# A GRU run in parallel over its chunks on eight Trainium2 cores: a rough projection ahead of the fine passes and the exact one beside them

## The chip, the cores and the metric

One program runs on the eight cores of a Trainium2 chip, four to a die. The metric is the device time of the slowest core in microseconds. Each core has TensorE (PE: products), VectorE (DVE), ScalarE (ACT), GpSimd (POOL), and SyncE (SP), which here only starts transfers. Two per cent is what a comparison of two kernels must exceed to count.

## The reference

For x of shape (2, 1024, 256) the reference computes

```python
def step(h, xt):                         # GRU, 1024 steps in a row
    gi = sigmoid(concat([xt, h]) @ W + W_b)
    r, u = gi[:, :256], gi[:, 256:]
    c = tanh(concat([xt, r * h]) @ U + U_b)
    return u * h + (1.0 - u) * c
x = x + attention(gru(x, cond))          # 16 heads, 4 key groups, ALiBi, causal
x = x + experts(haar(x, cond))           # two of eight experts per token
```

with all weights given as inputs. The change touches the GRU alone.

## The kernel before

Four cores share a batch row. Each computes the whole GRU of its row (`gru_phase`) and then a quarter of the attention and the experts. The 1024 positions are 64 chunks of 16 steps (`CHUNKS`, `STEPS`), all chunks side by side as columns, the 256 features as two tiles of 128 partitions. Numbers enter TensorE as a high fp16 part and a low remainder (`w_hi`, `w_lo`; `xT_hi`, `xT_lo`; `xp_hi`, `xp_lo`), with weights scaled by 64.

*Projection.* `xp` = x times the input weights plus bias, in 12 units (`units`) of 128 outputs by half the steps, six products of 128x512 each (high times high, low times high, high times low, two feature tiles each), L1096 to L1109. ScalarE reads a unit from its bank as `xp_hi`, VectorE as `xp_lo`.

*Fine passes.* The state at every chunk's start is unknown, so it is approached by iteration. For three passes (`PASSES`) the positions are 128 half chunks of 8 steps (`FINE`). Each step does gate products with `w_hi`, sigmoids (ScalarE), `fine_rh` and `fine_uh` (VectorE), candidate products, tanh, `fine_t`. The state is fp16 in the first two passes and fp32 in the third, which ScalarE stores as fp16 `path`. Between passes a scan along the half chunks (`follow`) gives the new starts. Inputs enter the sums as products of `xp_hi` with the identity, and products with zeros (`add_zeros`, `keep_warm`) fill waits of TensorE.

*Evaluation and linear passes.* `evaluate` computes the gates at the stored path with both parts of weights and inputs, four steps at a time. Two `linear_pass`es of 16 steps correct the path by a linearised recurrence. If the remainder is too large, `until_settled` runs exact passes, otherwise none. Then the attention begins.

The order is written out by hand: each engine runs its own program, with counting semaphores between them. Beside the passes ScalarE prepares weights of later stages from a generator (`preparation`), one instruction per step. POOL rotates the query weights (`rotation`) and makes low parts (`wkv_lo`, `wq_lo`, L490) and, in the first linear pass, `hist_hi` and the position rows of `q_a`. Transfers are started by SP in one list, and by ScalarE for the input weights.

## Time and profile before

| | us |
|---|---|
| three runs: median, lowest, highest | 306.81, 301.21, 307.71 |
| the profiled execution, own time | 300.37 |
| its span, slowest core (eight cores: 293.9 to 298.3) | 298.3 |
| busy PE, DVE, ACT, POOL | 242.0, 211.6, 172.9, 109.1 |
| mean granted TensorE clock by core | 0.948 to 0.960 |

The profile is one execution, seen on its slowest core; times inside count from the first instruction. The execution's own time is 2.1 us over the span. The granted clock is a share of TensorE's full 2.4 GHz. A product's duration reaches beyond the start of the next one, so I count products by the distance of their starts. The idle time of an engine and what ended it stand in brackets.

### The profile page before, as it was taken

How to read it: one execution, taken by the hardware profiler on the slowest of the kernel's cores; microseconds unless marked ns; L12 is line 12 of the kernel's file. 1: busy time of each engine (PE TensorE's matmuls, PEld its weight loads, DVE VectorE, ACT ScalarE, POOL GpSimd, SP SyncE). 2: the span in 40 equal slices, each digit the busy share in tenths (PEclk: the TensorE clock that was granted, in tenths of full speed). 3: DMA queues.
4: the chain of work that ended last, by engine and by line, in shares of the span. 5: the costliest groups of instructions: out<-in, count | busy, mean ns of one | idle time of the engine just before them, and what ended most of it. 6: DMA issues, size and time to landing. Idle time of an engine off the chain costs nothing. (4 is left out here: it accounts for less than half of the span.)

```text
span 298.3 us, 6947 instructions; the slowest of 8 cores (293.9 to 298.3 us)
## 1 busy us (share of the span) xinstructions
PE 242.0 (81%) x2695; PEld 169.2 (57%) x2695; DVE 211.6 (71%) x555; ACT 172.9 (58%) x412; POOL 109.1 (37%) x184
## 2 busy tenths in 40 slices
PE   0769878888777799989889982969977997979886
PEld 0624356776656688677767771544633443534775
DVE  3276744667898889996777762398699896965664
ACT  1726556666655666745566221344884985969431
POOL 1568500010300000043336550012566799778300
PEclk9968999999999999999999998695988997999999
DMA  3997000000000000000000000000000000000001
GB/s 124 268 312 199 3 1 3 2 3 0 2 0 3 2 1 2 0 3 2 2 2 2 2 3 8 5 0 0 2 0 0 1 2 0 0 2 1 3 0 37
DMA packets 7644, 7.50 MB, mean 25 GB/s; under 512 B 2358, under 2 KB 6134, under 8 KB 7606
## 3 DMA queue, kind: packets, MB, share of 16 engines
q1 hardware_dynamic: 6768, 6.20, 7.1%
q10 hardware_dynamic: 838, 0.79, 1.0%
q8 instruction: 24, 0.39, 0.6%
q14 instruction: 14, 0.11, 0.1%
HBM read 6.73 MB, written 0.26 MB: 23 GB/s over the span
## 5 line engine op out<-in xcount | busy, mean ns | idle before, releaser
L1531 POOL TENSOR_TENSOR probs_lo<-probs,probs_hi 128x512 f16<-128x512 f32 (+3 forms) x48 | 43.6, 917 | 42.3 <-ACT probs_hi L1591 41.8
L1658 DVE TENSOR_REDUCE peak<-att_bank 128x1 f32<-128x512 f32 (+3 forms) x48 | 25.6, 547 | 9.1 <-PE att_bank L1828 7.9
L1590 ACT ACTIVATE probs<-att_bank 128x512 f32<-128x512 f32 (+3 forms) x48 | 23.7, 494 | 12.4 <-PE att_bank L1855 9.4
L687 ACT ACTIVATE off<-gru_bank 128x128 f16<-128x128 f32 x32 | 8.9, 278 | 26.6 <-PE gru_bank L1289 24.3
L1591 ACT ACTIVATE probs_hi<-att_bank 128x512 f16<-128x512 f32 (+3 forms) x48 | 23.6, 492 | 0.0
L1825 PE MATMUL att_bank<-k_a,q_a 67*128 67x512 f16 (+3 forms) x48 | 16.8, 364 | 5.7 <-DVE peak L1658 4.8
L1685 DVE RECIPROCAL share<-prob_sums 128x128 f32<-128x128 f32 x16 | 14.7, 937 | 6.0 <-ACT prob_sums L1573 5.9
L1852 PE MATMUL att_bank<-q_a,k_a 97*128 97x512 f16 (+3 forms) x48 | 16.6, 345 | 2.2 <-ACT q_a L1563 1.5
L949 DVE SCALAR_TENSOR_TENSOR off_rh<-gru_bank,by_r 128x128 f16<-128x128 f32 x32 | 9.3, 291 | 11.8 <-PE gru_bank L1129 11.8
L1873 PE MATMUL att_bank<-probs_hi,v_hi 128*128 128x512 f16 (+3 forms) x48 | 16.9, 352 | 0.8 <-POOL probs_lo L1531 0.8
L1091 PE MATMUL gru_bank<-v_hi 128*64 128x256 f16 x80 | 11.5, 300 | 7.3 <-DMA xT<-in_xT 7.3
L1149 PE MATMUL gru_bank<-fine_rh,w_hi 128*128 128x128 f16 x92 | 9.1, 222 | 9.4 <-DVE fine_rh L858 4.2
L1873 PE MATMUL att_bank<-probs_hi,v_lo 128*128 128x512 f16 (+3 forms) x48 | 16.7, 347 | 0.0
L1853 PE MATMUL att_bank<-q_b,k_b 128*128 128x512 f16 (+3 forms) x48 | 16.5, 343 | 0.0
L1141 PE MATMUL gru_bank<-xp_hi,ident 128*128 128x256 f16 x72 | 14.9, 272 | 1.7 <-DVE xp_lo L756 1.7
L1873 PE MATMUL att_bank<-probs_lo,v_hi 128*128 128x512 f16 (+3 forms) x48 | 16.2, 338 | 0.0
L506 POOL MEMSET miss_sq<- 128x256 f32 x1 | 0.3, 317 | 40.3 <-DVE off_r L951 40.3
L1149 PE MATMUL gru_bank<-fine_t,w_hi 128*128 128x128 f16 x168 | 13.0, 220 | 2.2 <-DVE fine_t L774 0.9
L564 ACT ACTIVATE xp_hi<-gru_bank,scaled_bias 128x512 f16<-128x512 f32 x12 | 8.1, 686 | 10.9 <-PE gru_bank L1109 10.9
L1129 PE MATMUL gru_bank<-off,w_hi 128*128 128x64 f16 x128 | 9.3, 195 | 5.6 <-ACT off L687 2.7
L1091 PEld LDWEIGHTS gru_bank<-v_hi 128*64 128x64 f16 x80 | 9.1, 121 | 8.2 <-issue 7.6
L1155 PE MATMUL gru_bank<-zeros,w_hi 128*128 128x64 f16 x218 | 13.4, 193 | 0.0
(341 smaller groups left out, 799.8 us busy)
## 6 DMA issues: line engine op xcount, KB each, us to landing
xT<-in_xT SPq DMA_DIRECT2D x2, 512.0 KB, 7.8
wo_raw<-in_woT SPq DMA_DIRECT2D x2, 512.0 KB, 9.1
w_raw<-in_W ACTq DMA_DIRECT2D x1, 512.0 KB, 10.8
w_raw<-in_W SPq DMA_DIRECT2D x1, 512.0 KB, 12.3
wq_raw<-in_wqT SPq DMA_DIRECT2D x1, 512.0 KB, 12.2
w_raw<-in_w1T SPq DMA_DIRECT2D x1, 512.0 KB, 8.4
w_raw<-in_w2T SPq DMA_DIRECT2D x1, 512.0 KB, 11.6
w_raw<-in_U ACTq DMA_DIRECT2D x1, 256.0 KB, 12.7
```

The source lines that it names most:

```text
L1091: MM(bank[0:HD, 0:GROUPS * HD], kept.v_hi[:, 0, 0, HD:2 * HD], kept.v_hi[:, 0, :, HD:2 * HD], start=True, stop=True)
L1141: yield MM(bank[n % 2][:, 256 * m:256 * (m + 1)].rearrange("p (s a j) -> p s a j", s=2, a=HALVES), kept.ident16[:, :], xp_hi[:, KT * g + m ...
L1149: mm = MM(dst[:, m, :], w_hi[:, KT + k, g * D + m * P:g * D + (m + 1) * P], of(k), start=False, stop=True, skip_group_check=True)
L1531: G.tensor_tensor(tile_view(probs_lo[r], t), tile_view(probs[r], t), tile_view(probs_hi[r], t), ALU.subtract).then_inc(probs_split, 1)
L1590: A(tile_view(probs[r], t), tile, ACT.Exp, scale=SCORE_SCALE)
L1591: A(tile_view(probs_hi[r], t), tile, ACT.Exp, scale=SCORE_SCALE).then_inc(probs_set, 1)
L1658: V.tensor_reduce(peak[:, c, g, qb:qb + 1], m_bank[turns.index(("max", i)) % 2][:, 0:max_width(i)], AX.X, ALU.max).then_inc(peak_done, 1)
L1685: V.reciprocal(share[half][:, step, :], prob_sums[half][:, step, :]).then_inc(share_set, 1)
L1825: mm = MM(dst[:, 0:width], q_a[0:67, g, qb, :, :].rearrange("p h i -> p (h i)"), k_a[0:67, g, HALF_T * c:HALF_T * c + width], start=True, ...
L1852: MM(dst, k_a[0:97, g, keys], q_a[0:97, g, queries, :, :].rearrange("p b h i -> p (b h i)"), start=True, stop=False)
L1853: mm = MM(dst, k_b[:, g, keys], q_b[:, g, queries, :, :].rearrange("p b h i -> p (b h i)"), start=False, stop=True)
L1873: mm = MM(dst, v[:, kb, g, :], tile_view(p[r], t), start=(kb == 0 and i == 0), stop=True, skip_group_check=True)
```

## The change

The projection is split. A rough one (`xT_hi` with `w_hi`, two products per unit) gives `xp_hi` directly: eight units ahead of the first pass, four inside steps 1 and 2. Its banks are read by ScalarE and VectorE in turn. The full one (six products, less `xp_hi` by a product with the negative identity, so that the bank holds what becomes `xp_lo`) is cut into 84 products, of which `parts_ahead` gives each fine step two to four, in place of products with zeros; ScalarE stores the result. The units now take steps 0 to 3 and 8 to 11, or 4 to 7 and 12 to 15. The low parts of weights and x are made by VectorE inside the first two passes. The 36 products for warmth at the beginning go, as do those at the pass boundaries.

The third pass is fp16 except for its last two steps (`exact`), and VectorE writes its state straight into `path`; it starts from `start16`, so the second scan goes. `fine_lost`, `ends_t` and `next_t` move behind the evaluation's first `rh_at`. SP starts the recurrent weights' transfers once x is in. POOL casts their U part; its rotation of the query weights runs in the third pass, each operation behind a `fine_uh` or a `path`; its low parts and `select` move into the first linear pass.

```diff
+    ROUGH_BANK = (0, 2, 4, 1, 3, 5, 6, 7, 6, 7, 6, 7)
+    ROUGH_BY_DVE = (1, 3, 5, 6, 7, 9, 11)
+    FULL_PARTS = 3 * KT + 1
+    W_PIECES = [(KT * n + k, slice(D * g, D * (g + 1))) for n in range(2) for g in range(G3 // D) for k in range(KT)]
+    def parts_ahead(number, s):
+        if number == 0:
+            return (0, 2, 1) if s >= 4 else (0, 0, 0)
+        return (6 if s == 0 else 0, 2 + (number == 2 or s % 2), 1)
+    def full_units(number, s, with_step=True):
+        parts = sum(sum(parts_ahead(n, q)) for n in range(number + 1) for q in range(FINE if n < number else s))
+        parts += sum(parts_ahead(number, s)) if with_step else parts_ahead(number, s)[0]
+        return min(parts // FULL_PARTS, len(units))
...
+        sp.dma_start(kept.ident16[:, :], ins["ident16"]).then_inc(ident16_in, 16)
+        for c in range(2):
+            sp.wait_ge(x_in[c], 16)
...
+        def weights_high(part):
+            at = W_PARTS[part]
+            pool.wait_ge(w_in[1][part], 16)
+            for k in range(KT, 2 * KT):
+                G.tensor_scalar(w_hi[:, k, at], w_raw[:, k, at], WSCALE, None, ALU.mult).then_inc(u_hi_set, 1)
...
+        def rotation(n):
+            half = slice(HEADS // 2 * n, HEADS // 2 * (n + 1))
+            raw, cos_w, sin_w = wq_raw[:, half, :, :], by_head(cos[:, half], HD // 2), by_head(sin[:, half], HD // 2)
+            for x, first, second, op in ((0, cos_w, sin_w, ALU.subtract), (1, sin_w, cos_w, ALU.add)):
+                beside_step(6 * n + 3 * x)
+                step(G.tensor_tensor(even[:, :, :], raw[:, :, :, 0], first, ALU.mult))
+                beside_step(6 * n + 3 * x + 1)
+                step(G.tensor_tensor(odd[:, :, :], raw[:, :, :, 1], second, ALU.mult))
+                beside_step(6 * n + 3 * x + 2)
+                step(G.tensor_tensor(wq_turned[:, half, :, x], even[:, :, :], odd[:, :, :], op))
+            pool.sem_inc(rotated, 1)
+        def beside_step(i):
+            if i % 2 == 0:
+                pool.wait_ge(fine_uh_set, uh_number(PASSES - 1, i // 2))
+            else:
+                pool.wait_ge(path_set, 2 + i // 2)
...
+        def weight_low(i):
+            if i < 2:
+                pool.wait_ge(part_hi_set, i + 1)
+                step(G.tensor_tensor(kept.wkv_lo[:, i, :], wkv_raw[:, i, :], kept.wkv_hi[:, i, :], ALU.subtract))
+            else:
+                pool.wait_ge(part_hi_set, i // 2 + 2)
+                heads, cols = slice(4 * (i - 2), 4 * (i - 1)), slice(256 * (i - 2), 256 * (i - 1))
+                step(G.tensor_tensor(kept.wq_lo[:, cols], wq_turned[:, heads, :, :].rearrange("p h d x -> p (h d x)"), kept.wq_hi[:, cols], ALU.subtract))
...
+                if q < STRIPES:
+                    step(G.tensor_scalar(kept.select[:, q, :], kept.ident16[:, :], kept.stripe_is[:, q:q + 1], None, ALU.mult))
                 if q % 2:
                     position_rows(q // 2)
+                elif q >= QUAD:
+                    weight_low(q // 2 - 2)
...
+        def rough(n):
+            h, m = units[n]
+            act.wait_ge(xp_sums, n + 1)
+            A(unit_steps(xp_hi[:, m, :, :], h), unit_sums(banks[ROUGH_BANK[n]]), ACT.Identity, bias=scaled_bias[:, m:m + 1]).then_inc(xp_hi_act, 1)
+        def full(i):
+            h, m = units[i]
+            act.wait_ge(xp_sums, len(units) + i + 1)
+            A(unit_steps(xp_lo[:, m, :, :], h), unit_sums(off_bank[i % 2]), ACT.Identity, bias=scaled_bias[:, m:m + 1]).then_inc(xp_split, 1)
...
+        weights_high(1, 0)
...
+                if number == 0 and s in (1, 2):
+                    rough(2 * s + GT)
+                elif fill(full_units(number, s), 1) and s:
                     next(beside, None)
-                    if number == 1 and s == last:
-                        next(beside, None)
-            if precise:
-                keep_path(FINE - 1)
+            if number == PASSES - 1:
+                fill(len(units), 2)
...
+        x_high(0)
+        x_low(0, 0)
+        x_low(0, 1)
+        x_high(1)
+        dve.wait_ge(bias_set, 1)
+        for n in ROUGH_BY_DVE[:5]:
+            rough(n)
...
+            dve.wait_ge(fine_t_set, 2 * FINE)
+            V.tensor_copy(path[:, :, 0, :], start16[:, :, 0:FINE_CHUNKS:HALVES]).then_inc(path_set, 1)
             for s in range(FINE):
-                u = halves(fine_u[s % 2][:, :, :])
-                if s:
-                    dve.wait_ge(fine_h_set, 2 * last + s)
-                before = halves(fine_h[(s - 1) % 2][:, :, :]) if s else in_time(starts_t[:, :, :])
+                r, u, not_u, cand = (fine_r, fine_u, fine_not_u[s % 2], fine_cand) if exact(2, s) else (r16, u16[s % 3], not_u16[s % 2], cand16)
+                if s == last:
+                    dve.wait_ge(fine_h_set, 2 * last + 1)
+                    before = halves(fine_h[:, :, :])
+                elif s:
+                    dve.wait_ge(path_set, 1 + s)
+                    before = made(s - 1)
+                else:
+                    before = in_time(start16[:, :, :])
                 dve.wait_ge(r_set, 2 * FINE + s)
-                V.tensor_tensor(halves(fine_rh[:, :, :]), halves(fine_r[:, :, :]), before, ALU.mult).then_inc(fine_rh_set, 1)
+                V.tensor_tensor(halves(fine_rh[:, :, :]), halves(r[:, :, :]), before, ALU.mult).then_inc(fine_rh_set, 1)
                 dve.wait_ge(u_set, 2 * FINE + s)
                 if s < last:
-                    V.tensor_tensor(halves(fine_uh[:, :, :]), u, before, ALU.mult).then_inc(fine_uh_set, 1)
-                V.tensor_tensor(halves(fine_uh32[:, :, :]), u, before, ALU.mult).then_inc(uh32_fine_set, 1)
+                    V.tensor_tensor(halves(fine_uh[:, :, :]), halves(u[:, :, :]), before, ALU.mult).then_inc(fine_uh_set, 1)
+                if exact(2, s):
+                    V.tensor_tensor(halves(fine_uh32[:, :, :]), halves(u[:, :, :]), before, ALU.mult).then_inc(uh32_fine_set, 1)
+                dve.wait_ge(c_set, 2 * FINE + s + 1)
+                if s < last:
+                    V.tensor_tensor(fine_t[:, :, :], cand[:, :, :], not_u[:, :, :], ALU.mult).then_inc(fine_t_set, 1)
+                if exact(2, s):
+                    V.tensor_tensor(fine_t32[:, :, :], cand[:, :, :], not_u[:, :, :], ALU.mult).then_inc(t32_fine_set, 1)
+                    dve.wait_ge(t32_fine_set, s - last + 4)
+                    dve.wait_ge(uh32_fine_set, s - last + 2)
+                    state = V.tensor_tensor(fine_h[:, :, :], fine_t32[:, :, :], fine_uh32[:, :, :], ALU.add) if s < last else None
+                    if state is not None:
+                        state.then_inc(fine_h_set, 1)
+                if s < last:
+                    dve.wait_ge(fine_t_set, 2 * FINE + s + 1)
+                    dve.wait_ge(fine_uh_set, 2 * last + s)
+                    V.tensor_tensor(made(s), halves(fine_t[:, :, :]), halves(fine_uh[:, :, :]), ALU.add).then_inc(path_set, 1)
+                else:
+                    V.tensor_tensor(made(s), halves(fine_t32[:, :, :]), halves(fine_uh32[:, :, :]), ALU.add).then_inc(path_set, 1)
...
+        def ends_of_path():
+            dve.wait_ge(lost_set, 4 + last)
+            V.tensor_tensor(fine_lost[:, :, :], fine_uh32[:, :, :], fine_lost[:, :, :], ALU.subtract).then_inc(lost_set, 1)
...
-        pe.wait_ge(x_in[0], 16)
-        keep_warm(36)
...
+        def rough_unit(n):
+            h, m = units[n]
+            for k in range(KT):
+                mm = MM(unit_sums(banks[ROUGH_BANK[n]]), w_hi[:, k, P * m:P * (m + 1)], unit_steps(xT_hi[:, k, :, :], h), start=k == 0, stop=k == KT - 1)
+            mm.then_inc(xp_sums, 1)
+        def full_unit_parts():
+            for i, (h, m) in enumerate(units):
+                cols, bank = slice(P * m, P * (m + 1)), unit_sums(off_bank[i % 2])
+                if i < 2:
+                    pe.wait_ge((xp_hi_act, xp_hi_dve)[i], (5, 7)[i])
+                else:
+                    pe.wait_ge(xp_split, i - 1)
                 for k in range(KT):
-                    pe.wait_ge(w_split if i == 1 else w_hi_set, KT * (m >= 2 * KT) + k + 1)
-                    if i == 2:
-                        pe.wait_ge(x_split, 2 * KT)
-                    mm = MM(banks[n % 8][:, :], w[:, k, cols], x[:, k, at, :].rearrange("p l j -> p (l j)"), start=(k == 0 and i == 0), stop=(k == KT - 1 and i == 2))
-            mm.then_inc(xp_sums, 1)
-        pe.wait_ge(w_hi_set, 4 * KT)
-        pe.wait_ge(w_split, 4 * KT)
-        pe.wait_ge(ident_in, 32)
-        pe.wait_ge(xp_split, len(units))
+                    yield MM(bank, w_hi[:, k, cols], unit_steps(xT_hi[:, k, :, :], h), start=k == 0, stop=False, skip_group_check=True)
+                pe.wait_ge(ident_less_set, 1)
+                yield MM(bank, kept.ident_less[:, :], unit_steps(xp_hi[:, m, :, :], h), start=False, stop=False, skip_group_check=True)
+                pe.wait_ge(x_split, 3 * KT)
+                for k in range(KT):
+                    yield MM(bank, w_hi[:, k, cols], unit_steps(xT_lo[:, k, :, :], h), start=False, stop=False, skip_group_check=True)
+                for k in range(KT):
+                    pe.wait_ge(w_split, KT * (m // 2) + k + 1)
+                    mm = MM(bank, w_lo[:, k, cols], unit_steps(xT_hi[:, k, :, :], h), start=False, stop=k == KT - 1, skip_group_check=True)
+                    if k == KT - 1:
+                        mm.then_inc(xp_sums, 1)
+                    yield mm
...
+        for n in range(8):
+            pe.wait_ge(w_hi_set, 2 * KT if n % GT >= 4 else KT)
+            rough_unit(n)
...
+                take(full_parts, before)
                 new = (lambda k: fine_t[:, k, :]) if s else (lambda k: start16[:, k, :].rearrange("p (j a) -> p a j", a=HALVES))
                 pe.wait_ge(fine_t_set, FINE * number + s)
                 fine_products(r_bank, s, R, new).then_inc(r_sum, 1)
                 fine_products(u_bank, s, U, new).then_inc(u_sum, 1)
+                if number == 0 and s == 1:
+                    pe.wait_ge(u_hi_set, KT)
+                if number and s == 0:
+                    pe.wait_ge(layer_act, number)
                 take(ahead, 2)
-                add_zeros(c_bank, s, C, 6)
+                if number == 0 and s == 1:
+                    pe.wait_ge(xp_hi_dve, 4)
+                    rough_unit(8)
+                    pe.wait_ge(xp_hi_dve, 5)
+                    rough_unit(9)
+                elif number == 0 and s == 2:
+                    pe.wait_ge(xp_hi_act, 4)
+                    rough_unit(10)
+                elif behind_gates:
+                    take(full_parts, behind_gates)
+                else:
+                    add_zeros(c_bank, s, C, 6)
                 pe.wait_ge(fine_rh_set, with_state(number, s))
                 fine_products(c_bank, s, C, lambda k: fine_rh[:, k, :]).then_inc(c_sum_set, 1)
                 take(ahead, 1)
+                if number == 0 and s == 2:
+                    pe.wait_ge(xp_hi_dve, 6)
+                    rough_unit(11)
+                take(full_parts, behind_cand)
```

TensorE's program up to the first recurrent products. Before, 36 warm products and eleven units stand ahead of these rows, which are the last unit of the projection, the inputs (`xp_hi` by the identity), and the first step:

```order
L1109 MATMUL gru_bank<-xT_hi,w_hi 128x512 x2
L1109 MATMUL gru_bank<-xT_hi,w_lo 128x512 x2
L1109 MATMUL gru_bank<-xT_lo,w_hi 128x512 x2
L1141 MATMUL gru_bank<-xp_hi,ident 128x256 x9
L1149 MATMUL gru_bank<-fine_t,w_hi 128x128 x8
L1141 MATMUL gru_bank<-xp_hi,ident 128x256 x2
```

With the change, the whole program from its first product:

```order
L1182 MATMUL gru_bank<-xT_hi,w_hi 128x512 x16
L1246 MATMUL gru_bank<-xp_hi,ident 128x256 x12
L1254 MATMUL gru_bank<-fine_t,w_hi 128x128 x8
L1182 MATMUL gru_bank<-xT_hi,w_hi 128x512 x4
L1254 MATMUL gru_bank<-fine_rh,w_hi 128x128 x4
L1254 MATMUL gru_bank<-fine_uh,w_hi 128x128 x8
```

Sixteen projection products of 512 columns stand ahead of the inputs instead of 72, and the first step holds four more.

TensorE in a step of the first pass. Before:

```order
L1149 MATMUL gru_bank<-fine_t,w_hi 128x128 x8
L1141 MATMUL gru_bank<-xp_hi,ident 128x256 x2
L1155 MATMUL gru_bank<-zeros,w_hi 128x64 x6
L1149 MATMUL gru_bank<-fine_rh,w_hi 128x128 x4
L1141 MATMUL gru_bank<-xp_hi,ident 128x256
L1149 MATMUL gru_bank<-fine_uh,w_hi 128x128 x8
L1155 MATMUL gru_bank<-zeros,w_hi 128x64 x4
```

With the change (step 7 of the first pass):

```order
L1254 MATMUL gru_bank<-fine_t,w_hi 128x128 x8
L1246 MATMUL gru_bank<-xp_hi,ident 128x256 x2
L1202 MATMUL gru_bank<-xT_hi,w_lo 128x512
L1194 MATMUL gru_bank<-xT_hi,w_hi 128x512
L1254 MATMUL gru_bank<-fine_rh,w_hi 128x128 x4
L1246 MATMUL gru_bank<-xp_hi,ident 128x256
L1194 MATMUL gru_bank<-xT_hi,w_hi 128x512
L1254 MATMUL gru_bank<-fine_uh,w_hi 128x128 x8
```

Products of the full projection stand where those with zeros stood.

VectorE in the third pass's second step (`u_1`, `not_u_1` are buffers; `decay` is in this step alone). Before:

```order
L858 TENSOR_TENSOR fine_rh<-fine_r,fine_h 128x256
L861 TENSOR_TENSOR fine_uh<-fine_u,fine_h 128x256
L862 TENSOR_TENSOR fine_uh<-fine_u,fine_h 128x256
L866 TENSOR_TENSOR decay<-kept_t 128x128
L873 TENSOR_TENSOR fine_t<-fine_cand,fine_not_u 128x256
L874 TENSOR_TENSOR fine_t<-fine_cand,fine_not_u 128x256
L879 TENSOR_TENSOR fine_h<-fine_t,fine_uh 128x256
```

With the change:

```order
L930 TENSOR_TENSOR fine_rh<-r,path 128x256
L933 TENSOR_TENSOR fine_uh<-u_1,path 128x256
L938 TENSOR_TENSOR fine_t<-cand,not_u_1 128x256
L949 TENSOR_TENSOR path<-fine_t,fine_uh 128x2x2x64
L955 TENSOR_TENSOR decay<-kept_t 128x128
```

Six fp32 operations of a step have become four in fp16.

## Rows read from the trace of the kernel before

**Rows 1.** Windows, slowest core: stretch, length, busy us of engines (instructions), clock, DMA.
```profile
80.70:105.20 24.50, 19.23 (x274) 15.81 (x275) 21.52 (x54) 14.20 (x44) 1.21 (x2) 1.00 0.01 2
105.20:123.70 18.50, 18.18 (x165) 15.63 (x164) 17.30 (x30) 13.87 (x26) 0.00 (x0) 1.00 0.01 1
```
**Rows 2.** Windows, TensorE alone, in the projection ahead of the fine passes.
```profile
19.50:23.50 4.00, 4.00 (x11) 0.50 1.01 306
25.00:35.00 10.00, 10.00 (x48) 1.00 0.34 91
```
**Rows 3.** Timeline, 7 to 40 us: start, us, engine, line, output<-inputs, shapes, [idle before].
```profile
7.29 5.54 PE L1091 MATMUL gru_bank<-v_hi 128*64 128x256 f16 x36 [7.29 <-DMA xT<-in_xT]
...
11.49 2.03 POOL L441 CAST xT_hi<-xT 128x512 f16<-128x512 f32 x2 [2.44 <-DMA xT<-in_xT]
...
12.60 1.15 ACT L541 ACTIVATE w_hi<-w_raw 128x512 f16<-128x512 f32 x2 [0.52 <-DMA w_raw<-in_W]
...
14.75 3.81 DVE L734 TENSOR_TENSOR xT_lo<-xT,xT_hi 128x512 f16<-128x512 f32 x4
...
19.75 0.69 ACT L564 ACTIVATE xp_hi<-gru_bank,scaled_bias 128x512 f16<-128x512 f32 x1 [3.46 <-PE gru_bank L1109]
...
38.39 0.38 ACT L633 ACTIVATE not_u<-gru_bank 128x256 f16<-128x256 f32 x1 [1.37 <-PE gru_bank L1141]
...
39.78 0.62 PE L1149 MATMUL gru_bank<-fine_t,w_hi 128*128 128x128 f16 x8 [0.88 <-DVE fine_t L774]
```
**Rows 4.** Timeline, one step of the first pass, and first steps of the second.
```profile
42.25 0.62 PE L1149 MATMUL gru_bank<-fine_t,w_hi 128*128 128x128 f16 x8
...
43.17 0.29 DVE L780 TENSOR_TENSOR fine_rh<-r,h 128x256 f16<-128x256 f16 x1 [0.45 <-ACT r L627]
...
43.65 0.29 DVE L783 TENSOR_TENSOR fine_uh<-u,h 128x256 f16<-128x256 f16 x1 [0.19 <-ACT u L631]
...
44.37 0.29 DVE L790 TENSOR_TENSOR fine_t<-cand,not_u 128x256 f16<-128x256 f16 x1 [0.43 <-ACT cand L636]
...
44.72 0.62 PE L1149 MATMUL gru_bank<-fine_t,w_hi 128*128 128x128 f16 x8
...
58.73 0.63 PE L1149 MATMUL gru_bank<-start,w_hi 128*128 128x128 f16 x8 [0.59 <-DVE start L768]
...
61.33 0.62 PE L1149 MATMUL gru_bank<-fine_t,w_hi 128*128 128x128 f16 x8
```
**Rows 5.** Timeline, second pass: GpSimd's low parts and VectorE's products beside them.
```profile
71.42 0.73 POOL L490 TENSOR_TENSOR wkv_lo<-wkv_raw,wkv_hi 128x256 f16<-128x256 f32 x1 [4.34 <-ACT wkv_raw L587]
...
71.54 0.76 DVE L835 TENSOR_TENSOR lost<-lost,u 128x256 f16<-128x256 f16 x1
...
76.82 1.24 DVE L839 TENSOR_TENSOR kept<-kept,u 128x256 f16<-128x256 f16 x1
```
**Rows 6.** Timeline, third pass and first rows of the evaluation.
```profile
80.75 0.63 PE L1149 MATMUL gru_bank<-start,w_hi 128*128 128x128 f16 x8 [0.58 <-DVE start L768]
...
97.80 0.62 PE L1149 MATMUL gru_bank<-fine_t,w_hi 128*128 128x128 f16 x8
...
100.53 0.62 PE L1149 MATMUL gru_bank<-fine_t,w_hi 128*128 128x128 f16 x8
...
104.05 0.74 DVE L768 TENSOR_TENSOR_SCAN next_t<-kept_t,ends_t 128x128 f32<-128x128 f32 x2
...
105.21 0.69 DVE L927 TENSOR_TENSOR rh_at<-r_at,path 128x512 f32<-128x512 f32 x1 [0.41 <-DVE next_t L768]
...
106.59 0.69 DVE L933 TENSOR_TENSOR rh_lo_at<-rh_at,rh_hi_at 128x512 f16<-128x512 f32 x1 [0.16 <-ACT rh_hi_at L671]
```
**Rows 7.** Timeline, first linear pass: a product beside GpSimd's q_a rows.
```profile
127.08 1.05 POOL L478 CAST q_a<-slope_rest 32x512 f16<-32x512 f32 x1
...
127.78 0.49 DVE L951 TENSOR_TENSOR off_r<-off,r_at 128x128 f16<-128x128 f16 x1
```
**Rows 8.** DMA view: issue by line, KB, median us from issue to landing.
```profile
w_raw<-in_W SPq DMA_DIRECT2D x1, 512.0 KB, 12.3
```

323 lines of the change are left out of this document (149 added, 174 removed).

## The prediction

> **What bounds the kernel now.** I read the windows view for where the time lies, then the timeline for who ends each wait. The fine passes and the evaluation run at full clock [rows 1]; the exact projection ahead of them is the stretch the change empties. It has two halves. For the first half TensorE waits for transfers and castings: the second half of x is in at 11.49, W's first part at 12.60, and the castings of weights and x follow on ScalarE and POOL [rows 3]. Then 72 products of 128x512 run, partly at half speed: 11 touch a stretch of 4 us at a granted clock of 0.50, 48 one of 10 us at 1.00 [rows 2]. Less the one or two begun before it that is 0.43 and 0.215 us each, the levels of 1.2 and 2.4 GHz. The 36 warm products of 256 columns before them take 5.54 us [rows 3]; all at the upper level they would take 3.9, so some 15 of them, 3.2 us, ran at the lower. The first fine activation stands at 38.39, the first recurrent product at 39.78 [rows 3].
>
> A fine step is a ring: gate products, ScalarE's sigmoids, VectorE's r*h, candidate products, tanh, VectorE's fine_t, next gate products. It takes 2.47 us (42.25 to 44.72), and 24 such steps stand in a row [rows 4]. In the third pass every VectorE operation is fp32 and the step takes 2.73 us (97.80 to 100.53) [rows 6]. The evaluation behind it keeps VectorE 17.3 of 18.5 us busy [rows 1]. The linear passes follow with a ring of their own, and nothing from there on is touched but what fills their gaps.
>
> **A, the beginning.** Only 16 of 72 projection products now stand ahead of the first fine inputs: two each for units 0 to 7. They want both halves of x cast (now all by VectorE) and the first weight parts (ScalarE). The second half of x I leave at 11.49, since it had the head of its queue already. Its two strided castings on VectorE have no row; the nearest are 0.95 us each for xT_lo (four in 3.81) and 1.0 each for POOL's castings of x, and below them 0.57 for unstrided halves of w_hi on ScalarE [rows 3]. I take 0.9, the nearest in layout: 13.3. W's first part came at 12.60 with four large transfers in flight. SP now holds the recurrent weights back until x is in, so I take 12.2, with 12.6 as the other end; casting W (1.15) ends at 13.4. The U part, half as wide, hides behind the first four units. So TensorE starts at 13.4.
>
> The 36 warm products are gone, so it starts cold. All sixteen at full speed cost 3.4 us, all at half speed 6.9. I take the cold part to be as long as it was on the warm products, 3.2 us: 7.5 products cold, 8.5 warm at 0.215, together 5.0, end at 18.4. ScalarE then has rough unit 4 (its sum ready at 17.1, 0.69), two halves of recurrent W (1.15) and ident_less (128 columns, 0.3 by a 256-column sigmoid's 0.38) in its queue before the first sigmoid: free at 19.3, first sigmoid at 19.4, and 1.39 us later, as from 38.39 to 39.78, the first recurrent product: 20.8. The twelve fp16 inputs (0.11 each) lie in that gap. The gain is **19.0 us**, between 16.5 (all cold, W at 12.6, castings at 1.0) and 20.6 (all warm). The Trainium skill's page "TensorE: Matmul & The Clock Gate", section "What's actually happening", says that the throttled state is the default and activity releases it; the rows agree, and by that rule alone a start without warm products can only be at the low level.
>
> The other engines' share: POOL casts the U part of the recurrent weights (two of 128x256). SP issues them after x, so they come at about 16 and are wanted at 21.5 by the first r*h products. ScalarE's exponential moves ahead of the sines; its table load leaves the path, but ScalarE waited for W anyway [rows 3]: nothing.
>
> **B, pass one.** Units 8 to 11 run inside steps 1 and 2. Four rough products take 0.86 us behind the gates, where fine_rh comes 0.92 after fine_t's products start [rows 4] and two inputs and six zeros stood before: about 0.1 late. VectorE gets x_low pieces (0.5) between fine_uh and fine_t, whose distance is 0.72 (43.65 to 44.37), and an eviction (0.7) or a w_lo piece (half of one) behind kept: 0.1 twice. The pass boundary gets six products of 512 (1.3) beside the layer: 0.1. Sum: **0.4 us lost**. From step 4 on three full-projection products take the place of ten zeros: 0.65 for about 0.4 of filler, inside gaps. The eviction to xp_lo (0.69) fits where casts of the same shape stood.
>
> **C, pass two.** POOL's low parts leave. Beside them VectorE's fp16 products took 0.76 twice and 1.24 once instead of 0.28 [rows 5]; the ring lost 0.13, 0.13 and 0.8, so 1.1 comes back. A w_lo piece per step on VectorE costs 0.08 x 7, a third 512-column product in odd steps 0.05 x 4, the boundary 0.1. Net **0.2 gained**.
>
> **D, pass three.** Before, seven steps took 19.8 us (80.75 to 100.53), the first the longest, with the second scan in front and fp32 products, the last 2.73 [rows 6]. Now the first costs 2.60 as in pass two (58.73 to 61.33 [rows 4]), five cost 2.47, the exact one 2.75: 17.7, so 2.1 less. But the rotation's twelve POOL operations (128x256, about 0.7 as wkv_lo [rows 5]) are hung on fine_uh and on path alternately. One hung on path runs in the gap before fine_rh. One hung on fine_uh starts about 0.1 after its end and outlasts the gap to fine_t: by 0.2 each, as VectorE's product ended 0.15 after POOL's at 72.15 [rows 5]: 6 x 0.2 = 1.2. Ends: nothing, and 12 x 0.35. Three filler products behind the gates: 0.3. The tail is also changed: rh_at no longer waits for the scans (it stood 4.68 behind the last gates and can stand at 3.9), but fine_lost, ends_t, and the scans (two fp32 products of half rh_at's 0.69, and 0.74) now stand between rh_at and rh_lo, which TensorE awaits. From the last gates to rh_lo were 6.06 us (100.53 to 106.59 [rows 6]); I count 6.9: 0.85 lost. Net **0.25 lost**. The page "SBUF — State Buffer", section "SBUF: two separate sides", of the Trainium skill calls the pair of ports shared by VectorE and GpSimd an exclusive lock, held for an instruction, against VectorE operations with two SBUF inputs. The stretched rows agree. By that rule each of the twelve could block a product, not six, which is the second rival below.
>
> **E, the linear pass.** POOL gets four selects and six low parts (0.7 each as above) between copies. Its q_a beside off_r made that 0.49 instead of 0.28 [rows 7]. Select and q_a in one step, twice: 0.5 each at most; others 0.1: **1.0 lost**, 0 to 3. ScalarE's 27 remaining preparations have 31 slots.
>
> **Sum.** 19.0 - 0.4 + 0.2 - 0.25 - 1.0 = 17.5. The profiled execution's own time, 300.4 us, becomes 282.9. The three runs before spread from 301.2 to 307.7, their median 2.1% above the profiled one; a median after may stand near the profiled value or as far above it, 283 or 289, and I set the number between: **285.5**.
>
> **Rivals.** First, the late recurrent weights: SP issues them at about 11.5 instead of 2.15, behind a wait, and everything behind them in its queue moves by 9 us. If they again need 12.3 us to land [rows 8], they come at 23.8, are cast by 25.0, and the first recurrent product stands at 25.1: 4.3 later, 287.2 profiled. For it: the same queue carries 25 transfers. Against: fewer are ahead of them. 15%.
>
> Second, POOL and VectorE collide in more places (12 x 0.35 in pass three, 3 in the linear pass, the slope chain beside pass one 0.5): 5.5 more, 288.4. 15%.
>
> Third, fewer collisions and a clock that comes up sooner: 1.2 + 1.0 + 1.2 back, 279.5. 15%.
>
> Fourth, the slower side: without warm products TensorE's clock stays at 1.2 GHz into the passes. A step issues 24 products of 128 columns, three inputs of 256 and about 3.5 of 512: 4.7 us at half speed against a 2.47 ring, 2.2 lost per step. It decides from 8 of the 24 steps (17.5 / 2.2) for a loss, from 11 for over 2%; all of them would give 336. For it: it fell to 0.50 after TensorE stood still from 12.8. Against: the third pass, the least busy, was granted 1.00 throughout at 19.2 of 24.5 us busy [rows 1], and the new steps are denser. 3%. That the fp16 path leaves a state the linear correction cannot settle, so that the exact pass (16 steps of at least 2.47) runs, would give 322 or more; the path was stored in fp16 before too. 2%.
>
> **Chances.** The sum holds 50%, the rivals 15, 15, 15, 3 and 2. The range 279.5 to 292 takes in the favourable rival's edge, both unfavourable ones and both places of the median. Two per cent is about what a measurement of this kernel can tell. Faster by over 2% (below 300.7 against 306.8, or 17.5 of 300.4 like for like): 0.94; within: 0.02; slower: 0.04.
>
> **What would show it.** The first recurrent product at 20.8 (A); pass starts 2.47 us a step (B, C); third-pass steps of 2.5 to 2.7, with stretched fine_t beside POOL (D); rh_lo 6.9 behind the last gates; linear-pass steps near 1.8 at first (E). A first product past 24, or a clock below 1.00 in the passes, would make it wrong.

## The result

The changed kernel takes 281.69 us (median of four runs, 280.62 to 282.43); the kernel before, in the same comparison, 304.01 (299.34 to 307.71). The ratio is 0.938, 95% interval 0.931 to 0.945: faster by 6.2%. The profiled execution took 282.43 us against 300.4, 17.9 less, where the sum of the prediction said 17.5. The total came out nearly as summed, but several terms did not, as the stages show. The number forecast for the median was 285.5, 3.8 too high: it left room for a median above the profiled execution, and here the profiled execution is the slowest of the four.

The spans of the profiled execution, of the fastest and the slowest core:

```profile
core 3: 276.3 us, clock 0.969
core 7: 280.6 us, clock 0.957
```

The page's engine line and two of its rows of tenths, to be held beside those of the kernel before in the section on its profile:

```profile
PE 233.3 (83%) x2475; PEld 158.0 (56%) x2475; DVE 200.3 (71%) x548; ACT 170.5 (61%) x404; POOL 108.8 (39%) x186
PE   0289999998989999888998738689778979968886
PEclk9999999999999999999999968969887997999999
```

TensorE has 220 instructions fewer and is dense from the third fortieth on. On this core the clock's only dents lie in attention; the dent in the projection, which the core shown before had, is gone.

**The beginning.** Timeline of core 7, the rows that answer to [rows 3]:

```profile
10.55 1.08 DVE L787 CAST xT_hi<-xT 128x512 f16<-128x512 f32 x2 [1.11 <-DMA xT<-in_xT]
10.61 0.37 SPq L418 DMA_DIRECT2D w_raw<-in_W  x1
11.17 1.76 ACT L589 ACTIVATE w_hi<-w_raw 128x512 f16<-128x512 f32 x4 [2.13 <-DMA w_raw<-in_W]
12.46 6.00 PE L1182 MATMUL gru_bank<-xT_hi,w_hi 128*128 128x512 f16 x16 [12.46 <-ACT w_hi L589]
17.51 1.14 ACT L589 ACTIVATE w_hi<-w_raw 128x512 f16<-128x512 f32 x2
19.16 0.38 ACT L682 ACTIVATE not_u<-gru_bank 128x256 f16<-128x256 f32 x1 [0.32 <-PE gru_bank L1246]
20.68 0.61 PE L1254 MATMUL gru_bank<-fine_t,w_hi 128*128 128x128 f16 x8 [0.68 <-DVE fine_t L829]
```

x's second half is in at 10.55 (11.49 before), W's first part at 11.17 (12.60). The two strided castings take 1.08 together. The sixteen rough products take 6.0 us, so most of them run at 0.43. The first recurrent product stands at 20.68, where the kernel before had 39.78.

**The third pass.** Its first two steps, its last gates and what one GpSimd operation does:

```profile
61.21 0.62 PE L1254 MATMUL gru_bank<-start,w_hi 128*128 128x128 f16 x8
64.03 0.62 PE L1254 MATMUL gru_bank<-fine_t,w_hi 128*128 128x128 f16 x8 [0.32 <-DVE fine_t L938]
...
65.87 0.73 POOL L488 TENSOR_TENSOR wq_turned<-even,odd 128x256 f32<-128x256 f32 x1 [0.76 <-DVE fine_uh L933]
66.20 0.55 DVE L938 TENSOR_TENSOR fine_t<-cand,not_u 128x256 f16<-128x256 f16 x1 [0.47 <-ACT cand L687]
...
80.29 0.62 PE L1254 MATMUL gru_bank<-fine_t,w_hi 128*128 128x128 f16 x8 [0.27 <-DVE fine_t L938]
84.36 0.69 DVE L1009 TENSOR_TENSOR rh_at<-r_at,path 128x512 f32<-128x512 f32 x1 [0.93 <-ACT r_at L710]
...
85.89 0.74 DVE L823 TENSOR_TENSOR_SCAN next_t<-kept_t,ends_t 128x128 f32<-128x128 f32 x2
...
87.20 0.68 DVE L1015 TENSOR_TENSOR rh_lo_at<-rh_at,rh_hi_at 128x512 f16<-128x512 f32 x1
```

Seven steps take 19.08 us (19.78 before, [rows 6]). fine_t, 0.29 when alone, takes 0.55 and ends 0.15 after GpSimd's product, whose operands it does not share. rh_at stands 4.07 behind the last gates and rh_lo 6.91.

**All cores.** The same landmarks can be read on each of the eight cores. Here are their means, in us; they are worked out, not rows of a view:

```
stage                                       before   after   gain
start to the first recurrent product         37.34   20.48  16.86
pass one (to pass two's first product)       19.34   19.01   0.33
pass two                                     22.11   21.52   0.59
seven steps of pass three                    20.25   19.08   1.17
last gates to rh_lo                           6.06    6.91  -0.85
rh_lo to the first linear step (evaluation)  17.55   17.05   0.50
linear passes                                54.81   54.92  -0.11
rest (attention and mixture)                118.85  119.88  -1.03
span                                        296.3   278.8   17.5
```

After the change the passes agree within 0.03 us on all cores. Before it they did not, and above all the beginning did not: the first recurrent product stood between 35.15 and 39.78, now between 19.53 and 21.07. The time is that of the slowest core, so a spread of 4.6 us was paid as well.

A part of what the passes gain in these means is the clock's. In the kernel before, seven of the eight cores stood at a granted clock of 0.50 for a stretch inside the three passes, and the core shown is the one that did not. A window at the start of pass three in the kernel before, on core 3 and on the core shown, core 4 (length, busy us of PE, PEld, DVE, ACT and POOL, granted clock, DMA):

```profile
77.70:85.20 7.50, 6.20 (x59) 5.58 (x60) 6.86 (x18) 3.58 (x11) 1.68 (x3) 0.66 0.00 0
```
```profile
77.70:85.20 7.50, 4.96 (x66) 4.22 (x66) 7.07 (x19) 4.03 (x14) 1.81 (x3) 1.00 0.00 0
```

The cores without such a stretch took 18.94, 22.02 and 19.78 us for the three parts. So of the 2.09 us that the means of the passes gain, 0.96 goes with the clock and 1.13 with the work. In the change's profiled execution no core has a clock below 1.00 in the passes. No run varied what keeps it up.

### The profile page after: what moved, and what is told of

It is laid out like the page before. It is cut to its first block and busy times, and to the rows that moved or that the text cites. A ratio compares the mean times of both kernels' runs of the same rounds, so it can differ in the third digit from the quotient of the medians.

```text
span 280.6 us, 6481 instructions; the slowest of 8 cores (276.3 to 280.6 us)
## 1 busy us (share of the span) xinstructions
PE 233.3 (83%) x2475; PEld 158.0 (56%) x2475; DVE 200.3 (71%) x548; ACT 170.5 (61%) x404; POOL 108.8 (39%) x186
## 5 line engine op out<-in xcount | busy, mean ns | idle before, releaser
L1722 ACT ACTIVATE probs_hi<-att_bank 128x512 f16<-128x512 f32 (+3 forms) x48 | 23.6, 492 | 0.0
L732 ACT ACTIVATE off<-gru_bank 128x128 f16<-128x128 f32 x32 | 8.9, 278 | 24.1 <-PE gru_bank L1420 21.1
L1182 PE MATMUL gru_bank<-xT_hi,w_hi 128*128 128x512 f16 x24 | 8.2, 497 | 12.5 <-ACT w_hi L589 12.5
L687 ACT ACTIVATE cand<-gru_bank 128x256 f16<-128x256 f32 x22 | 8.5, 384 | 7.9 <-PE gru_bank L1254 7.9
L680 ACT ACTIVATE r<-gru_bank 128x256 f16<-128x256 f32 x21 | 8.1, 384 | 8.3 <-PE gru_bank L1254 8.3
L1254 PEld LDWEIGHTS gru_bank<-fine_t,w_hi 128*128 128x128 f16 x168 | 9.5, 98 | 6.4 <-DVE fine_t L938 2.8
L1956 PEld LDWEIGHTS att_bank<-k_a,q_a 67*128 67x128 f16 x48 | 5.0, 105 | 13.2 <-DVE peak L1789 8.2
L1254 PE MATMUL gru_bank<-fine_uh,w_hi 128*128 128x128 f16 x160 | 12.2, 219 | 0.0
```

What stands on the lines that cost most here:

```text
L1254: mm = MM(dst[:, m, :], w_hi[:, KT + k, g * D + m * P:g * D + (m + 1) * P], of(k), start=False, stop=True, skip_group_check=True)
L1722: A(tile_view(probs_hi[r], t), tile, ACT.Exp, scale=SCORE_SCALE).then_inc(probs_set, 1)
L1956: mm = MM(dst[:, 0:width], q_a[0:67, g, qb, :, :].rearrange("p h i -> p (h i)"), k_a[0:67, g, HALF_T * c:HALF_T * c + width], start=True, ...
```

## The experiments

Each of the twelve runs is read by the same landmarks. From the first recurrent product to the end of the linear passes a stage that an edit does not touch repeats within 0.05 us at full clock, which is what makes tenths readable. The beginning does not repeat so well. Over the eight profiled executions whose beginning is that of the change, the first recurrent product stands between 19.84 and 20.48 in the mean over cores, 20.09 on average, and the change's own 20.48 is the latest.

### Warm products put back (a_warm36)

```diff
         pe.wait_ge(warm_set, 1)
+        pe.wait_ge(x_in[0], 16)
+        keep_warm(36)
```

> The change with the 36 warm products of 256 columns put back ahead of the rough ones. In the changed kernel the sixteen rough products took 6.0 us (12.46 to 18.4), all but the last few issued 0.43 us apart. Theory: the cold products cost little, because ScalarE's queue ends the beginning: its second weight cast waits for SP's weight part (issued at 10.6, 6.2 us to landing, so 16.8), takes 1.15, and ident_less and the first sigmoid follow. The rough products shrink to about 3.5 us and end near 16.3, the first recurrent product comes at 19.8 to 20.2 instead of 20.68, 0.5 to 0.9 us earlier. Rival one: TensorE alone ends the beginning, then the whole 2.5 us come back and the first recurrent product stands at 18.2. Rival two: the warm products delay the rough ones (they end at 12.9) and are followed by a stretch at a granted clock of 0.50 as in the kernel before; then the first recurrent product is at 20.7 or later and nothing or less than nothing is gained. Attention's length is not touched in any of them.

TensorE on core 0, and on core 1:

```profile
5.46 6.60 PE L1173 MATMUL gru_bank<-v_hi 128*64 128x256 f16 x36 [5.46 <-DMA xT<-in_xT]
12.08 3.61 PE L1184 MATMUL gru_bank<-xT_hi,w_hi 128*128 128x512 f16 x16
...
17.88 0.61 PE L1256 MATMUL gru_bank<-fine_t,w_hi 128*128 128x128 f16 x8 [0.64 <-DVE fine_t L829]
```
```profile
9.23 6.06 PE L1173 MATMUL gru_bank<-v_hi 128*64 128x256 f16 x36 [9.23 <-DMA xT<-in_xT]
15.23 3.63 PE L1184 MATMUL gru_bank<-xT_hi,w_hi 128*128 128x512 f16 x16
```

My theory fell. ScalarE's queue ends nothing: its cast of the recurrent weights ran at 15.02 on core 0, and the rough products' end decides. From their first to the first fine input they took 3.70 on every core, against 5.75 in the mean without warm products, and where x came early all of it came back (rival one). Where x came late the warm products stood in the way. Over the cores the first recurrent product came at 19.34, 0.5 to 1.1 earlier than in the eight executions without them, and 0.11 of that was given back in pass one, which took 19.28 on core 4 and 19.58 on core 2. In time it was 281.13 against 281.69, ratio 0.933 (0.927 to 0.939), not separable from the change.

### The same products dropped from the kernel before (f_before_cold)

```diff
         pe.wait_ge(x_in[0], 16)
-        keep_warm(36)
```

> The kernel before without its 36 warm products, which the change drops together with the exact projection. It tells what dropping them is worth where all 72 projection products stand on the path. Theory: the first dozen or so products run at 0.43 us instead of 0.215, but TensorE waits for transfers and castings in the first half of the projection anyway, so only part of 2.5 us shows; on the cores whose granted clock fell to 0.50 behind the warm products that stretch goes, 1.7 us back. The first recurrent product, 37.34 in the mean over cores in the kernel before, comes between 36.5 and 39.0, and attention stays at 118 to 120. Rival one: the whole cold part is on the path and nothing is given back, 39.5 to 40. Rival two: the low stretch at 16 to 25 has nothing to do with the warm products and stays on half of the cores.

Two windows of core 4 (length, busy us of PE, PEld, DVE, ACT and POOL, granted clock, DMA), first of this kernel, then of the kernel before:

```profile
19.50:23.00 3.50, 3.50 (x11) 1.27 (x10) 1.14 (x2) 0.69 (x1) 2.81 (x9) 1.00 1.01 287
```
```profile
19.50:23.00 3.50, 3.50 (x10) 1.25 (x9) 0.75 (x1) 1.37 (x2) 2.65 (x11) 0.50 1.05 324
```

Both touch nearly as many products and both run them at 0.43 us. In the kernel before the granted clock is 0.50. Here the window prints 1.00 on all eight cores, but it prints 1.00 also where the trace has no entry of the clock, and no core has one before 20.6 us. On core 4 TensorE started at 14.43, its first entry, of 1.00, stands at 22.51, and there the distance of the products falls from 0.43 to 0.215. So a start from rest shows in the products' distance and in a late first entry, and not in the printed clock; a clock taken back later is printed as 0.50. The warm products avoided the first and on half of the cores were followed by the second. The first recurrent product stands at 38.12 (37.34 before). Pass three is 0.27 shorter, as two cores and not five stood at 0.50 at its start. The ratio is 0.9985 (0.996 to 1.001): in that kernel the warm products bought nothing that can be measured.

### Warm products that wait for nothing (i_warm_free, m_warm36_free)

```diff
         pe.wait_ge(warm_set, 1)
+        keep_warm(60)
```

The second kernel has 36 of them.

> The change with 60 warm products that start as soon as their operand is filled (VectorE's fill ends at 3.0) and not once x is in. With 36 that waited for x, the sixteen rough products took 3.70 us on every core instead of 5.4 to 6.3 and the first recurrent product followed at 17.9 to 18.6 on the cores whose x came early, but on the four whose x came at 9.2 or so the warm products themselves ran until 14.2 and it stood at 20.0 to 21.0. Theory: 60 products from 3.1 end before 12 whatever x does (some 18 at 0.21 and the rest at 0.107 us), the rough products start at 12.1 to 13.0 and take 3.7 on all cores, and the first recurrent product stands at 17.9 to 18.8 on all, 2.0 earlier than the 20.48 that is the mean over cores in the changed kernel; the slowest core's span falls by 1.5 to 2. Rival: work this early is followed by a stretch at granted clock 0.50 within the rough products or pass one, or by one more such stretch in attention, and what was gained is given back.

Core 7, TensorE, and its windows in pass two and in the linear passes:

```profile
3.09 9.38 PE L1173 MATMUL gru_bank<-v_hi 128*64 128x256 f16 x60 [3.09 <-DVE v_hi L800]
12.41 3.63 PE L1183 MATMUL gru_bank<-xT_hi,w_hi 128*128 128x512 f16 x16
...
18.55 0.68 PE L1255 MATMUL gru_bank<-fine_t,w_hi 128*128 128x128 f16 x8 [0.97 <-DVE fine_t L829]
```
```profile
38.90:62.40 23.50, 23.50 (x219) 16.82 (x218) 16.09 (x57) 15.47 (x43) 0.23 (x1) 0.81 0.01 1
...
112.30:168.00 55.70, 50.26 (x890) 40.69 (x888) 41.27 (x167) 28.11 (x70) 31.51 (x64) 0.81 0.01 2
```

The beginning is as forecast: 18.10 in the mean, 2.4 earlier than in the change's profiled execution and 2.0 earlier than the average of the eight, on all cores. The rival is right in that the gain is given back, but not in its level: it named a stretch at 0.50, and what came is 0.81 from about 17 us to the end of the linear passes. Pass two takes 23.55 instead of 21.52, the evaluation 20.18 instead of 17.05. The time is 288.75, 7 us more.

The mean clock over the span tells which cores stood so in each execution: 0.857 to 0.872, against 0.956 and more on the others. In the four executions it was eight, four, four and six cores. The ten others spanned 274 to 278 us, 276.5 in the mean, against 278.1 over all cores and executions of the change, so there the early start was a gain of 1.6.

That the 60 warm products bring the lower clock is likely and not shown. One execution in four of a_warm36, d_fp32_gates, j_rotation_dve and m_warm36_free had two or four cores at a mean clock of 0.84 to 0.89 too, and took 287.3 to 290.8 us, and two of these kernels have no warm products. That is 4 of 48 executions of all kernels with the rough beginning but this one, against 4 of 4. The page "TensorE: Matmul & The Clock Gate" of the Trainium skill, section "Seeing it yourself", names a peak-current limiter that takes a whole die to 13/16 of the clock once three of its cores run dense products. The level fits 0.81. The rest fits less well: in the fourth execution two cores of a die kept 0.956 and 0.957 beside two at 0.863 and 0.872, and in every other profiled execution with this beginning the dense passes of all eight cores ran at 1.00.

> The change with 36 warm products that start at 3.1 and wait for nothing, where 60 such gave a first recurrent product at 18.1 but were followed by a granted clock of 0.81 from 16 us to the end of the linear passes. They end near 9, some 3 us ahead of the rough products. Theory: what was followed by the lower clock is TensorE at work without a break from 3.1 through the passes; a pause of 3 us ahead of the rough products avoids it in most executions, but in that pause the gain is lost as well: the rough products run at 0.43 again for a part, and the first recurrent product stands at 19.5 to 20.5, 0 to 1.0 earlier. Rival one: the rough products still run at 0.215 after the pause (3.7 us), and the first recurrent product stands at 18.1 to 18.6 with the clock at 1.00 in the passes, which would make it the best beginning. Rival two: any early warm products bring the 0.81.

TensorE of the kernel with 36, on core 0, then on core 1:

```profile
12.27 3.61 PE L1183 MATMUL gru_bank<-xT_hi,w_hi 128*128 128x512 f16 x16 [3.08 <-ACT w_hi L589]
```
```profile
11.85 5.30 PE L1183 MATMUL gru_bank<-xT_hi,w_hi 128*128 128x512 f16 x16 [3.17 <-DVE xT_hi L787]
```

A window of core 1:

```profile
12.00:15.00 3.00, 3.00 (x10) 1.10 (x9) 1.35 (x2) 1.69 (x4) 0.33 (x1) 0.66 0.88 255
```

On four cores, after pauses of 2.0, 2.1, 2.9 and 3.1 us, the rough products still ran at 0.215. On the other four, after pauses of 1.9, 3.2, 3.5 and 5.0 us, the granted clock fell to 0.50, on one of them before the rough products began and on three within them. The longest pauses are among these, but the pause alone does not separate the two groups. The first recurrent product stands at 18.59 in the mean, and by core between 16.49 and 20.86: the rough products went as the rival said on four cores and as the theory said on the other four. The passes ran at 1.00 in the profiled execution. The median was 281.22, ratio 0.931 (0.925 to 0.937), not separable from the change either.

### The recurrent weights issued at once (b_no_hold)

```diff
-        for c in range(2):
-            sp.wait_ge(x_in[c], 16)
```

> The change without SP's wait for x ahead of the recurrent weights' transfers, so that they are issued at once. Theory: with four large transfers in flight, W's first part comes as late as in the kernel before (12.60 instead of 11.17) and x's second half at 11.5 instead of 10.55; the rough products start 1.0 to 1.4 us later, the first recurrent product at 21.7 to 22.1 instead of 20.68, less what ScalarE's cast of the recurrent weights, now early, gives back (up to 0.5): 0.5 to 1.4 us slower. Rival: the order at the queues decides, not the number in flight, and nothing changes before the rough products; then the earlier cast gains up to 0.5.

The first recurrent product comes at 21.25 in the mean, 0.77 later than in the change's profiled execution and 1.16 later than the average of the eight, with everything behind it unchanged. Against the former the rough products start 0.4 later, and take 6.1 instead of 5.75. One core, at 23.12, accounts for 0.27 of the mean. The wait is worth some 0.8 to 1.2, as the theory said; the 282.09 (0.936, 0.932 to 0.941) agrees and is too coarse to show it.

### What lies beside the passes (g_fewer_full)

```diff
                 for k in range(KT):
-                    yield MM(bank, w_hi[:, k, cols], unit_steps(xT_lo[:, k, :, :], h), start=False, stop=False, skip_group_check=True)
+                    yield None
                 for k in range(KT):
                     pe.wait_ge(w_split, KT * (m // 2) + k + 1)
-                    mm = MM(bank, w_lo[:, k, cols], unit_steps(xT_hi[:, k, :, :], h), start=False, stop=k == KT - 1, skip_group_check=True)
...
+                    if k == KT - 1:
+                        MM(bank, w_lo[:, k, cols], unit_steps(xT_hi[:, k, :, :], h), start=False, stop=True, skip_group_check=True).then_inc(xp_sums, 1)
+                    yield None
```

> The change with three of the seven products of each full projection unit left out (both with x's low part and one of the two with W's low part), 36 of 84 products of 512 columns, 7.7 us of TensorE at full clock; the values in xp_lo lack those parts. It prices what lies beside the passes. Theory: they are hidden. The seven steps of pass one come to 18.9 to 19.0 (19.01 in the changed kernel), pass two to 21.3 to 21.5 (21.52), pass three to 18.9 to 19.1 (19.08): 0.1 to 0.5 less in all. Rival one: a part of the 84 products delays candidate products in each step, and a fifth of their time or more, over 1.5 us, comes back. Rival two: TensorE is less busy and the granted clock falls below 1.00 in the passes, so they get longer.

Nothing came back in the sum. The passes were longer by 0.10, 0.07 and 0.04 (19.11, 21.59, 19.12). So 36 of the products that the change moved are hidden in all, and thinning them does not help; the granted clock stayed at 1.00 in the passes. By step it is less even: from the last gates of pass two to pass three it took 3.75 instead of 3.97, and four steps of pass two were 0.07 or 0.08 longer. Why less work makes steps longer I have not settled.

### The price of GpSimd in pass three (c_no_rotation, j_rotation_dve)

The first kernel leaves the rotation's twelve operations out:

```diff
-                step(G.tensor_tensor(even[:, :, :], raw[:, :, :, 0], first, ALU.mult))
...
-                step(G.tensor_tensor(odd[:, :, :], raw[:, :, :, 1], second, ALU.mult))
...
-                step(G.tensor_tensor(wq_turned[:, half, :, x], even[:, :, :], odd[:, :, :], op))
```

> The change without the rotation's twelve POOL operations beside the third pass (they are left out, so its result has no position rotation; one fill of the tile at the program's start stands for it). It prices the shared side of VectorE and POOL in pass three. Theory, from the stretched fine_t of the changed kernel (0.58, 0.55, 0.44, 0.34, 0.55, 0.44 where 0.29 is unstretched) and its fine_rh (0.31 to 0.50): seven steps take 17.8 to 18.1 us instead of 19.08, 1.0 to 1.3 less. Rival one: the stretching is hidden by products that TensorE has to do anyway, and less than 0.4 comes back. Rival two: the collisions also cost what the records do not show as stretched operations, and the steps fall to 2.47 each, 17.3 in all, 1.8 less.

Seven steps take 17.83 on every core, 1.25 less, and all six fp16 fine_t of the pass take the same:

```profile
L936 DVE TENSOR_TENSOR fine_t<-cand,not_u x6: 292/292/294, 62.7 to 75.3; 128x256 f16<-128x256 f16 x6
```

The prediction's six collisions at 0.2 us were 1.2. The second kernel keeps the work and gives it to VectorE, one operation behind fine_uh and one behind path in each of six steps (an excerpt of the edit):

```diff
                     V.tensor_tensor(halves(fine_uh[:, :, :]), halves(u[:, :, :]), before, ALU.mult).then_inc(fine_uh_set, 1)
+                if not exact(2, s):
+                    next(turning, None)
...
+                if s < last - 1:
+                    next(turning, None)
```

> The change with the rotation's twelve operations on VectorE itself, one behind fine_uh and one behind the path's sum in each of the third pass's first six steps, instead of on POOL. Leaving them out took 1.25 us off the pass (19.08 to 17.83). Theory: the price was VectorE waiting for POOL at the side they share. VectorE stands idle 0.47 to 0.50 us behind fine_uh and 0.65 behind the path, and an fp32 product of 128x256 takes it 0.42, so they fit: seven steps take 17.8 to 18.3, 0.8 to 1.3 less than with POOL. Rival one: the operations' strided operands take 0.6 or more on VectorE, fine_t comes 0.15 late six times, and under 0.5 is gained. Rival two: no gain, or a loss, as behind the path a rotation operation meets fine_lost and decay and pushes fine_rh back.

```profile
67.35 0.28 DVE L953 TENSOR_TENSOR fine_uh<-u,path 128x256 f16<-128x256 f16 x1
67.55 0.42 DVE L922 TENSOR_TENSOR odd<-wq_raw,cos 128x256 f32<-128x256 f32 x1
68.34 0.29 DVE L960 TENSOR_TENSOR fine_t<-cand,not_u 128x256 f16<-128x256 f16 x1 [0.37 <-ACT cand L685]
```

VectorE does in 0.42 what took GpSimd 0.61 to 0.73, with the strided operands, and still waits 0.37 for the candidate. Seven steps take 18.14, 0.94 less than in the change; the theory holds.

### fp32 gates in pass three again (d_fp32_gates)

```diff
+    def fp32_gates(number, s):
+        return number == PASSES - 1
...
-                    A((fine_r if exact(number, s) else r16)[:, :, :], fine_sums(r_bank, s), ACT.Sigmoid, scale=1 / WSCALE).then_inc(r_set, 1)
+                    A((fine_r if fp32_gates(number, s) else r16)[:, :, :], fine_sums(r_bank, s), ACT.Sigmoid, scale=1 / WSCALE).then_inc(r_set, 1)
```

and so for u, not_u, the candidate and their readers.

> The change with r, u, not_u and the candidate of all eight third-pass steps in fp32 tiles again, while the states still go to the path in fp16. It prices the half of the change that made the third pass fp16. Prediction's price: 2.1 us over seven steps without collisions. Theory: every VectorE operation that reads an fp32 tile takes 0.42 instead of 0.29 for 256 columns as in the kernel before (fine_t 0.418 there), two or three of them stand in the ring, so 0.25 to 0.35 a step, and POOL's operations of about 0.65 collide with more of them: seven steps 20.8 to 21.6 instead of 19.08, 1.8 to 2.5 more. Rival: the ring of the third pass is set by TensorE's denser work and by POOL, not by VectorE's formats; then under 0.7 more, the net difference that was measured between the two kernels' third passes.

Seven steps take 20.56, 1.48 more, below the theory's range and above the rival's. One of its fine_t, beside a GpSimd operation:

```profile
66.76 0.72 DVE L941 TENSOR_TENSOR fine_t<-fine_cand,fine_not_u 128x256 f16<-128x256 f32 x1 [0.44 <-ACT fine_cand L690]
```

Alone an fp32 product takes 0.42, beside GpSimd up to 0.72 where the fp16 one takes up to 0.58. By step, the five between the first and the last went from 2.77, 2.66, 2.59, 2.77 and 2.66 to 3.04, 2.93, 2.86, 3.03 and 2.93: 0.27 each, inside the theory's 0.25 to 0.35. The first grew by 0.13, and the last, fp32 in both kernels, by nothing; that is what the theory's range had not counted. Without GpSimd's rotation the same five took 2.74 or 2.75 in the kernel before, which has the state in fp32 too, and 2.51 in the kernel without the rotation, 0.23 apart. So per step the two prices nearly add.

### The end of the path (e_scan_late, l_tail_and_dve)

```diff
                 dve.wait_ge(rh4_hi_set, n + 1)
                 V.tensor_tensor(rh_lo_at[n % 2][:, :, :, :], rh_at[n % 2][:, :, :, :], rh_hi_at[n % 2][:, :, :, :], ALU.subtract).then_inc(rh4_lo_set, 1)
+                if n == 0:
+                    off_start()
```

(and off_start's call ahead of it is gone)

> The change with fine_lost, ends_t, the scans and the start of the linear pass moved once more, behind the first rh_lo of the evaluation instead of ahead of it. It prices the tail of the third pass. In the changed kernel rh_lo stands 6.91 behind the last gates on every core, and evaluation takes 17.05 from there, where the kernel before had 6.06 and 17.55. Theory: the 2.2 us of end-of-pass work only changes its place in VectorE's queue. rh_lo follows rh_at at about 5.2 behind the last gates, 1.7 earlier, and the evaluation behind it grows by as much less what TensorE, served earlier, can hand to VectorE in the gaps: the sum of both, 23.96 in the changed kernel, falls by 0 to 0.5. Rival: TensorE's candidate products of the first quad are on the path, and the whole 1.7 is gained; or the other side, the first linear product now waits for the scans' result, and the sum grows.

rh_lo stands at 5.46, 1.45 earlier, and the evaluation takes 19.25, 2.20 more: the sum is 24.71, 0.75 slower. What TensorE got earlier was worth nothing, and the scans stood in VectorE's way instead.

The last kernel has the rotation on VectorE, and the tail split:

```diff
         third_pass()
+        ends_of_path()
         evaluate()
...
         def off_start():
-            ends_of_path()
+            starts_of_path()
```

> Meant to beat both: the change with the rotation on VectorE in the gaps of the third pass, and with fine_lost and ends_t ahead of the evaluation's first rh_at, the scans behind it. From the last gates to the first linear product it took 23.61 us in the kernel before (all ahead of rh_at), 23.96 in the change (all behind rh_at), 24.71 with all behind rh_lo. Theory: VectorE is busy without a break from rh_at on, and what it does in the 0.93 us that it stands idle ahead of rh_at is gained: fine_lost and ends_t take 0.85, so rh_at stays at 4.1 behind the last gates, rh_lo comes at 6.1, and the sum falls to 23.1 to 23.2. With 0.94 from the third pass (18.14 instead of 19.08) that is 1.7 to 1.8 less in every core, about 0.6 per cent of the whole. Rival: TensorE's order of products, not VectorE, sets the evaluation, and the sum is 23.6 or more.

```profile
83.51 0.69 DVE L1036 TENSOR_TENSOR rh_at<-r_at,path 128x512 f32<-128x512 f32 x1
...
86.92 0.69 DVE L1036 TENSOR_TENSOR rh_at<-r_at,path 128x512 f32<-128x512 f32 x1 [0.21 <-ACT r_at L708]
88.23 0.69 DVE L1013 TENSOR_TENSOR less_c<-path,c_at 128x512 f32<-128x512 f16 x1 [0.62 <-ACT c_at L711]
```

rh_at kept its place and rh_lo came 0.92 earlier, as forecast; the evaluation gave 0.79 of it back, and the sum was 23.83, not 23.1. VectorE no longer idles 0.93 ahead of the first rh_at, but 0.21 and 0.62 ahead of the second and of less_c, waiting for ScalarE. By these rows the second quad waits for TensorE's and ScalarE's chain, which this order on VectorE did not move. The rival, 23.6 or more, was right.

> The change as it is, once more, on the same chip as the version with the rotation on VectorE and the split tail. Theory: the same durations by stage as before within 0.05 us (passes 19.01, 21.52, 19.08; tail and evaluation 23.96; linear passes 54.9), so that 1.7 us separate the two in the stages and about 0.994 in the ratio; its attention again differs between cores by the granted clock alone, some 118 us on a core at 0.969 and 121 at 0.957. Rival: part of the difference between the kernels is the chip's or the day's, and the stages move too.

The stages repeat as stated, to within 0.01 but for the beginning (19.97 instead of 20.48). Against the kernel before on the same chip the change stands at 0.9335 (0.930 to 0.937), median 281.34, and the last kernel at 0.9306 (0.927 to 0.935), median 280.28. The intervals overlap. By the stages, which repeat to hundredths, the last kernel is 1.07 us faster than the change (0.94 and 0.13), less than the 1.7 of the theory, and the medians differ by 1.06: a small gain, carried by the stages and not by the ratio. The rival holds for the beginning alone, which moved by half a microsecond.

## Why the prediction came out as it did, step by step

**A, the beginning.** The forecast was 20.8 and 19.0 us of gain; core 7 had 20.68 and 19.1. Three terms were mis-sized and cancelled. VectorE's strided casting takes 0.55, not 0.9: the nearest row in layout was a product with two inputs. W landed at 11.17 instead of 12.2. These two made TensorE start 0.9 early. Against them the cold part was longer: I took 3.2 us of it from the warm products, whose rows were of another shape and came ahead of other work, and summed 5.0 for the sixteen products; on the core shown they took 6.1 to the first input, and over the eight cores 5.1 to 6.3, so 5.0 lay below all of them. It was the rough products and not ScalarE's queue, which the prediction had as the last link (free at 19.3), that ended the beginning; the run with warm products showed it. And the step rested on one core of the kernel before, the latest of eight: in the mean over cores the gain is 16.9.

**B, pass one.** Forecast 0.4 lost, measured 0.07 lost on the core shown. The losses were there, and a term that nobody had summed cancelled them. Steps 1 to 3 took 2.50, 2.61 and 2.57 instead of 2.47 each, and from the pass's last gates to the first of pass two it took 3.93 instead of 3.70: 0.50 lost. But step 4 took 2.90 in the kernel before and 2.47 in the change. Two rows of that step in the kernel before, the core shown:

```profile
47.62 0.38 ACT L627 ACTIVATE r<-gru_bank 128x256 f16<-128x256 f32 x1 [0.30 <-PE gru_bank L1149]
48.54 0.29 DVE L780 TENSOR_TENSOR fine_rh<-r,h 128x256 f16<-128x256 f16 x1 [0.87 <-ACT r L627]
```

fine_rh started 0.54 behind the end of r there, and 0.11 behind it in the steps around. What held it stays open. That the total was small is luck.

**C, pass two.** Forecast 0.2 gained, measured 0.5. The direction was right. The even steps, which hold a w_lo piece and no third product, stayed at 2.47, so the 0.56 summed for the pieces was not there. The odd steps were 2.51, 0.04 more for 0.05 summed, and two of them had been 2.61 beside GpSimd. At the boundary 0.35 came back (3.97 instead of 4.32), half of the 0.7 that was summed.

**D, pass three.** The steps were forecast at 19.2 and took 19.08. The price of the collisions, 1.2, measured 1.25, and those hung on fine_uh paid it, as stated. The exclusive lock that the Trainium skill's page "SBUF — State Buffer" describes in its section "SBUF: two separate sides" agrees with the rows where the two met: VectorE's product ended 0.15 behind GpSimd's operation. The operations hung on path met a gap and stretched fine_rh by 0.08 at most. What fp16 and the missing second scan save was put at 2.1: without the collisions it is 1.95 (19.78 against 17.83), 0.82 of it in the first step (3.35 against 2.53). The tail went from 6.06 to 6.91, the 0.85 of the forecast, but this step failed in what it left out: the evaluation behind it, costed at nothing, gave 0.5 back. In the kernel before VectorE idled 0.17 and 0.37 there, waiting for ScalarE ahead of the second rh_at and of less_c; with rh_lo later these waits are gone, and with rh_lo early again (l_tail_and_dve) they return. The two rows of the kernel before:

```profile
108.05 0.69 DVE L927 TENSOR_TENSOR rh_at<-r_at,path 128x512 f32<-128x512 f32 x1 [0.17 <-ACT r_at L665]
109.11 0.69 DVE L904 TENSOR_TENSOR less_c<-path,c_at 128x512 f32<-128x512 f16 x1 [0.37 <-ACT c_at L668]
```

The net of D, forecast 0.25 lost, was 0.35 gained on the core shown.

**E, the linear pass.** Forecast 1.0 lost, measured 0.11 for both passes, in every core. GpSimd's selects and low parts nearly all fell into VectorE's gaps. The view of the tile off_u in the first pass (ns, shortest, median, longest):

```profile
L1034 DVE TENSOR_TENSOR off_u<-off,u_at x16: 276/284/759, 104.7 to 129.9; 128x128 f16<-128x128 f16 x16
```

One of sixteen was stretched, off_r in the first pass never beyond 0.31. I had taken one stretched row [rows 7] as typical.

**What had no step.** The rest of the kernel was costed at nothing and took 1.0 us more in the mean, 2.1 between the two profiled slowest cores. Windows of the change, core 7:

```profile
180.00:200.00 20.00, 17.57 (x100) 9.43 (x100) 15.49 (x29) 14.10 (x31) 9.22 (x10) 0.83 0.00 1
200.00:220.00 20.00, 15.72 (x90) 8.57 (x90) 16.80 (x33) 12.91 (x31) 13.91 (x20) 0.83 0.00 0
```

and core 3 of the same execution:

```profile
180.00:200.00 20.00, 16.96 (x105) 9.26 (x104) 16.17 (x29) 15.16 (x32) 10.04 (x12) 0.90 0.00 1
200.00:220.00 20.00, 16.82 (x108) 9.25 (x107) 17.49 (x35) 14.53 (x33) 14.88 (x21) 0.93 0.00 1
```

The same instructions, the same program, 121.4 us on one core and 118.3 on the other. Over the four runs cores with mean clock 0.969 span 276.3 us, those at 0.963 span 278.5 and those at 0.956 or 0.957 span 279.9, each on average. So the granted clock in attention goes with some 4 us between cores, and the slowest core is one with a low clock there. The traces agree with the loss in the mean: behind the linear passes TensorE stood at a clock of 0.50 for 19.3 us in the mean over cores before and for 21.1 after. That the change makes attention more prone to it is not shown: those times range from 18.8 to 21.5 over the eight executions with the change's beginning, and the means of other kernels with the same beginning lie between 119.1 and 119.9, those of the two older ones at 118.8. Why stays open.

**The sum.** On the core shown the gains were 19.1, -0.07, 0.5, 0.35 and -0.1 for A to E, 19.8 together, and -2.1 for the rest, 17.7 in all. The 17.5 of the forecast is met because B to E came out 2.1 better than summed and attention 2.1 worse than the nothing that it was put at. That is luck.

**The rivals.** The recurrent weights were not late; SP's wait gained 0.8 to 1.2. The wider collisions did not come. The clock did not stay low in the passes of any profiled execution without warm products; the one in which it fell had them. But the argument against this rival, that the third pass had been granted 1.00 throughout, held for the core shown and two others: the remaining five cores of the same execution stood at 0.50 at its start.

## What to carry to other kernels

Read a landmark on every core before a term is summed against one: here the slowest core's beginning was 2.4 us behind the mean, and that spread was part of the gain. A granted clock, too, is one core's: what the core shown did not have, seven others did. Work that is taken off the path may be hidden in the gaps of a ring of waits, and a helper engine that shares a side with the ring's engine may cost more than doing its work on the ring's engine itself, in its idle time. Judge warm products by the granted clock behind them and by all cores, not by the products that they warm.

## What the runs showed of the hardware

Products that start from rest run at half speed (0.43 us for 512 columns, 7 to 14 of them in the change), and the printed granted clock of 1.00 does not show it, since the trace has no entry of the clock until it rises: on core 7 of the change the first stands at 17.3 us, where the distance falls to 0.215. The kernel with nine microseconds of warm products ahead of dense passes had two or more cores of a die at a clock near 0.81 in each of its four executions, for 150 us in the profiled one. The same came in 4 of 48 executions of the others, with and without warm products, so the cause is not shown; in all their profiled executions the passes ran at 1.00. After pauses of 1.9 to 5.0 us TensorE was found at either level: still at full clock after 3.1 on one core, at 0.50 after 1.9 on another. A VectorE fp16 product of 0.29 us beside a GpSimd product takes up to 0.58, and an fp32 one of 0.42 up to 0.72.
